# Decays inside a chunk: sums on TensorE and exponentials, or a prefix scan of exponentials on VectorE

## What was changed

The logarithms g stay in rows. ScalarE takes exp(g) of each token straight from the turned rows (`erow`). VectorE masks it (`elater`: exp(g_i) where j < i, else 0) and runs a prefix scan along i: product with `elater` plus the constant `diag`, 1 where i = j. Its output is `decay`, already masked. A second scan at the end of c = 7 gives `fromst`: the product of exp(g) from the chunk's start; the first column of `erow` is moved to `firsts` and zeroed, so that the scan starts anew with each chunk. The two sums on TensorE, the blockwise turns and the mask on VectorE, one of GpSimd's two products and one of ScalarE's two exponentials for each half are gone. The statistics of the next group's x move from c = 3 to c = 2, and beta's rows are turned before g's. The squares and the normalised outputs of the recurrence are kept for 4 chunks (`on` is a ring of 4) and ScalarE waits until the chunk four before is turned.

```diff
@@ _jobs
-        dense += [(name, r, hf) for name in ("grow", "brow") for hf in range(2)]
-        dense += [("decay", r, hf) for hf in range(2)]
+        dense += [(name, r, hf) for name in ("brow", "grow") for hf in range(2)]
         dense += [("l2", r, b, hf) for b in range(2) for hf in range(2)] + [("gateT", r)]
-        dense += [("fromstart", r, hf) for hf in range(2)]
         dense += [("pairs", r, q) for q in range(4)]
@@ gpsimd
-                pool.wait_ge(*copied(g, "decay", 1))
-                pool.tensor_tensor(pmask, decay[:], bc_mid(cst[:, C_UPTO:C_UPTO + C], NCH), ALU.mult) \
-                    .then_inc(mask_ready.sem, 1)
+                pool.wait_ge(decay_ready.sem, decay_ready.at(g, 1))
                 pool.wait_ge(*copied(g, "brow", 1))
                 pool.tensor_tensor(am, decay[:], brow[:], ALU.mult).then_inc(mask_ready.sem, 1)
@@ scalar
+                if g:
+                    act.wait_ge(fromst_ready.sem, fromst_ready.at(g - 1, 1))
                 for hf in range(2):
                     act.wait_ge(*full_of(g, "xsT", hf))
...
                 if c == 3 and g is not None:
                     act.preload_act_table_set("natural_log_exp_and_others")
-                    exp_of(g, "decay", decay)
+                    exp_of(g, "grow", erow)
...
-                if c == 3 and g is not None:
-                    exp_of(g, "fromstart", fromst)
...
-                act.activation(bseq(on, c), bseq(o, c), ACT.Square, scale=VD ** -0.5).then_inc(osq_ready.sem, 1)
+                if p or c >= KEPT:
+                    act.wait_ge(oT_ready.sem, oT_ready.at(p, c + 1 - KEPT))
+                act.activation(on[:, c % KEPT], bseq(o, c), ACT.Square, scale=VD ** -0.5).then_inc(osq_ready.sem, 1)
@@ vector, early
-                if c == 2:
-
-                    for hf in range(2):
-                        dve.wait_ge(*full_of(g, "grow", hf))
-                        dve.transpose(gcol[:, 16 * hf:16 * hf + 16, :], chunks(bank(g, "grow", hf))) \
-                            .then_inc(emptied(g, "grow", hf), 1)
-                    dve.wait_ge(*copied(g, "grow", 0))
-                    dve.wait_ge(*copied(g, "grow", 1))
-                    dve.tensor_tensor(mcum, gcol, bc_mid(cst[:, C_UPTO:C_UPTO + C], NCH), ALU.mult) \
-                        .then_inc(mcum_ready.sem, 1)
-                if c == 3 and after is not None:
+                if c == 2 and after is not None:
                     statistics(after)
+                if c == 3:
+                    decays(g, link)
@@ vector, late
                     invert(g, range(10, HB - 1), link)
+                if c == 7:
+                    from_start(g, link)
+
+            def decays(g, link):
+
+                for hf in range(2):
+                    dve.wait_ge(*copied(g, "grow", hf))
+                link(dve.tensor_tensor(elater, erow, bc_mid(cst[:, C_BEFORE:C_BEFORE + C], NCH), ALU.mult))
+                dve.tensor_tensor_scan(flat(decay[:]), flat(elater), flat(diag[:]), 0.0, ALU.mult, ALU.add) \
+                    .then_inc(decay_ready.sem, 1)
+
+            def from_start(g, link):
+
+                dve.wait_ge(decay_ready.sem, decay_ready.at(g, 1))
+                link(dve.tensor_copy(firsts[:, :, 0], erow[:, :, 0]))
+                link(dve.memset(erow[:, :, 0], 0.0))
+                dve.tensor_tensor_scan(flat(fromst[:]), flat(erow), flat(firsts[:]), 0.0, ALU.mult, ALU.add) \
+                    .then_inc(fromst_ready.sem, 1)
@@ tensor
-                    pe.wait_ge(mcum_ready.sem, mcum_ready.at(g, 1))
-                    sums_of(g, "decay", C_LATER)
...
-                    if g is not None and c == 3:
-                        sums_of(g, "fromstart", C_HEAD)
```

More of the change, by code:

```diff
@@ L69 @@
 BEHIND = 8
+KEPT = 4
 def step_at(r, i, groups):
@@ L227, in build @@
         egend = sb("egend", [P, NCH])
+        firsts = sb("firsts", [P, NCH, C])
+        diag = sb("diag", [P, NCH, C])
         state = sb("state", [P, SEQ, VD])
@@ L233, in build @@
         o = sb("o", [P, NCH, VD])
-        on = sb("on", [P, NCH, VD])
+        on = sb("on", [P, KEPT, SEQ, VD])
         og = sb("og", [P, 2, N])
@@ L251, in build @@
         xin_flat = xin[:, :, :].rearrange("p t d -> p (t d)")
-        xs, gcol = tiles(xin_flat), chunks(rl[:, 0, :])
-        mcum = chunks(hT[:, :])
+        xs = tiles(xin_flat)
+        erow, elater = chunks(hT[:, :]), pmask
         gb = rl[:, :, :].rearrange("p k (t h r) -> p k t h r", h=H, r=C)
@@ L287, in build @@
         act_a = Signal("act_chain_a", 1)
-        dve_a = Signal("dve_chain_a", 48)
+        dve_a = Signal("dve_chain_a", 51)
         dve_b = Signal("dve_chain_b", 2 * NC_SEQ)
@@ L316, in build @@
         kq_ready = Signal("kq_ready", 2)
-        mcum_ready = Signal("mcum_ready", 1)
-        mask_ready = Signal("masked_decay_ready", 2)
+        decay_ready = Signal("decay_ready", 1)
+        fromst_ready = Signal("fromstart_ready", 1)
+        mask_ready = Signal("decay_beta_product_ready", 1)
         at_ready = Signal("at_ready", 4)
@@ L916, in _ @@
                 dve.memset(spare[:, n:n + 1], 0.0).then_inc(s.sem, 1)
+            dve.memset(firsts[:], 0.0)
             dve.memset(spare[:, 15:16], 0.0).then_inc(cst_ready.sem, 1)
@@ L922, in _ @@
             dve.tensor_scalar(wo[:, 1, :], wo_raw[:, 1, :], vecs[:, V_ON1:V_ON1 + 1], None, ALU.mult)
+            dve.tensor_tensor(diag[:], bc_mid(cst[:, C_UPTO:C_UPTO + C], NCH), bc_mid(cst[:, C_BEFORE:C_BEFORE + C], NCH),
+                              ALU.subtract)
             dve.tensor_copy(ident_b[:], ident).then_inc(cst_ready.sem, 1)
@@ L1058, in late, with flat @@
                     invert(g, range(10, HB - 1), link)
+                if c == 7:
+                    from_start(g, link)
+            def flat(t):
+                return t.rearrange("p c i -> p (c i)")
+            def decays(g, link):
[10 more added lines that the diff above has]
+                    .then_inc(fromst_ready.sem, 1)
             def new_hn(g):
@@ L1079, in scale @@
             def scale(p, g):
-                dve.wait_ge(*copied(g, "fromstart", 1))
+                dve.wait_ge(fromst_ready.sem, fromst_ready.at(g, 1))
                 if p is not None:
@@ L1102, in pairs @@
             def pairs(g):
-                dve.wait_ge(mask_ready.sem, mask_ready.at(g, 2))
+                dve.wait_ge(mask_ready.sem, mask_ready.at(g, 1))
                 for q in range(4):
@@ L1110, in pairs @@
                         .then_inc(at_ready.sem, 1)
-                    dve.tensor_tensor(pmask[:, eight, :], pr[:, :, 0:C], pmask[:, eight, :],
+                    dve.tensor_tensor(pmask[:, eight, :], pr[:, :, 0:C], decay[:, eight, :],
                                       ALU.mult).then_inc(emptied(g, "pairs", q), 1)
@@ L1170, in out_mean @@
                 dve.wait_ge(osq_ready.sem, osq_ready.at(p, c + 1))
-                dve.tensor_reduce(oms[:, c::NC_SEQ], bseq(on, c), AX.X, ALU.add).then_inc(oms_ready.sem, 1)
+                dve.tensor_reduce(oms[:, c::NC_SEQ], on[:, c % KEPT], AX.X, ALU.add).then_inc(oms_ready.sem, 1)
             def out_turn(p, c, link):
                 dve.wait_ge(orr_ready.sem, orr_ready.at(p, c + 1))
-                link(dve.tensor_tensor(bseq(on, c), bseq(o, c), bc_last(orr[:, c::NC_SEQ], VD), ALU.mult))
+                link(dve.tensor_tensor(on[:, c % KEPT], bseq(o, c), bc_last(orr[:, c::NC_SEQ], VD), ALU.mult))
                 for v2 in range(2):
-                    ins = dve.transpose(bchunk(og, v2, c), bseq(on, c)[:, :, v2 * 32:v2 * 32 + 32])
+                    ins = dve.transpose(bchunk(og, v2, c), on[:, c % KEPT][:, :, v2 * 32:v2 * 32 + 32])
                 ins.then_inc(oT_ready.sem, 1)
@@ L1366, in slot @@
                     pe.wait_ge(gb_ready.sem, gb_ready.at(g, 1))
-                    for name, kind in (("grow", 0), ("brow", 1)):
+                    for name, kind in (("brow", 1), ("grow", 0)):
                         for hf in range(2):
@@ L1384, in slot @@
                     project(g, c - 4)
[L1386 to L1389, removed]
             def pairs(g):
```

## The program it belongs to

```python
# x: 32 sequences of 256 tokens, 128 features; 4 heads, keys of 32, values of 64
xn = layernorm(x)
h = rmsnorm(layernorm(xn) * ln1_g + ln1_b)
q, k, v = (silu(causal_conv(h @ W)) for W in (Wq, Wk, Wv))   # q, k: l2-normalised
g = -exp(A_log) * softplus(h @ Wa + dt_bias)                 # log of the decay, per token and head
beta = sigmoid(h @ Wb)
for t in range(256):                                         # gated delta rule
    S = S * exp(g_t)
    delta = (v_t - k_t S) * beta_t
    S = S + k_t^T delta
    o_t = q_t S
y = xn + rmsnorm(o) * silu(h @ Wg) @ Wo
attn = gelu(layernorm(y) @ W2 + b2) + y
ffn = shared experts (2) + top 4 of 16 routed experts, gated
out = x + attn + ffn
```

## The kernel as it stood

| | |
|---|---|
| time, median of 3 runs | 1087.69 us (1086.55 to 1091.21) |
| profiled execution: its own time, its span | 1087.77 us, 1086.0 us |
| TensorE matmuls busy | 906.9 us, 84% of the span |
| VectorE busy | 734.0 us, 68% |
| ScalarE busy | 606.1 us, 56% |
| GpSimd busy | 288.2 us, 27% |
| mean granted TensorE clock | 0.911 of full speed |
| chain of work that ended last | TensorE 67%, VectorE 12%, ScalarE 9%, issue 8% |

### One profiled run, no edit

How to read it: one execution, slowest core, us unless ns; L and a number is a source line. 1 busy time by engine, 2 the same in 40 slices (tenths; PEclk the granted TensorE clock), 3 DMA queues, 4 the chain that set the end, 5 groups by cost and what they waited for, 6 DMA issues and landing times.

```text
span 1086.0 us, 43021 instructions
## 1 busy us (share of the span) xinstructions
PE 906.9 (84%) x19112; PEld 646.2 (60%) x19424; DVE 734.0 (68%) x1827; ACT 606.1 (56%) x1071; POOL 288.2 (27%) x380
## 2 busy tenths in 40 slices
PE   1686999878979899879989789788997999889864
PEld 1344666656666676656666466665666666656653
DVE  1567386866778577866778567784777876686451
ACT  3564574556835586464835468254873668333422
POOL 1030014412334212422243123331233422132241
PEclk9788799979999899979998699997999989996996
DMA  3025111430044111440034200441113401341100
GB/s 99 20 75 124 42 41 50 106 88 18 28 118 101 40 38 30 135 101 11 32 83 110 69 22 24 118 99 41 32 34 99 120 12 32 82 118 42 42 23 19
DMA packets 116936, 68.37 MB, mean 63 GB/s; under 512 B 71952, under 2 KB 97808, under 8 KB 116752
## 3 DMA queue, kind: packets, MB, share of 16 engines
q1 hardware_dynamic: 116752, 65.62, 22.6%
HBM read 52.49 MB, written 13.11 MB: 60 GB/s over the span
## 4 chain that ended last, share of the span: by engine, by line
PE 67%; DVE 12%; ACT 9%; issue 8%; DMA 1%; POOL 1%; SPq 0%; DVEq 0%; ACTq 0%; POOLq 0%
PE ps L1307 27%; PE ps L1326 21%; PE ps L1455 11%; DVE conv L935 3%; PE ps L1516 3%; PE ps L1313 2%; ACT raw L831 2%; ACT hid L804 2%; DVE hid L1147 2%; ACT L804 2%; PE ps L1359 1%; PE ps L1354 1%; DVE hn L1066 1%; DVE raw L1217 1%; DVE raw L1218 1%
## 5 line engine op out<-in xcount | busy, mean ns | idle before, releaser
L1455 PEld LDWEIGHTS ps<-wdown,hid 128*128 128x128 f32 x1152 | 160.8, 209 | 76.6 <-issue 61.2
L1455 PE MATMUL ps<-wdown,hid 128*128 128x128 f32 x1152 | 173.1, 299 | 29.4 <-DVE xres L1155 20.8
L1307 PE MATMUL ps<-xnT,wup 128*128 128x512 f32 x288 | 166.5, 662 | 0.0
L552 POOL TENSOR_TENSOR og<-og,ogate 128x128 f32<-128x128 f32 x128 | 80.6, 650 | 184.2 <-DVE og L1178 172.3
L935 DVE SCALAR_TENSOR_TENSOR conv<-raw,vecs,conv 128x1024 f32<-128x1024 f32 x96 | 123.5, 1286 | 3.3 <-ACT conv L648 1.0
L817 ACT ACTIVATE delta<-ps 128x256 f32<-128x256 f32 x64 | 24.3, 380 | 174.3 <-PE ps L1326 174.1
L522 POOL TENSOR_TENSOR omr<-oms,small 128x4 f32<-128x4 f32 x64 | 21.6, 337 | 369.3 <-DVE oms L1171 369.3
L1307 PE MATMUL ps<-hn,wproj 128*128 128x512 f32 x192 | 113.0, 720 | 3.2 <-DVE hn L1066 3.2
L804 ACT ACTIVATE hid<-ps 128x512 f32<-128x512 f32 x144 | 81.0, 597 | 42.6 <-PE ps L1307 42.2
L1147 DVE TENSOR_TENSOR hid<-hid,gates 128x512 f32<-128x512 f32 x128 | 90.0, 711 | 7.9 <-ACT hid L804 7.6
L523 POOL TENSOR_TENSOR orr<-omr,small 128x4 f32<-128x4 f32 x64 | 74.1, 1158 | 5.0
(11 more groups left out here) (152 smaller groups left out, 1897.1 us busy)
## 6 DMA issues: line engine op xcount, KB each, us to landing
gates<-scratch_gate_dram SPq DMA_DIRECT2D x256, 128.0 KB, 3.0
xin<-in_x_dram SPq DMA_DIRECT2D x8, 512.0 KB, 4.4
scratch_a_dram<-raw SPq DMA_DIRECT2D x8, 512.0 KB, 3.9
rl<-scratch_a_dram SPq DMA_DIRECT2D x32, 128.0 KB, 3.4
scratch_t_dram<-raw SPq DMA_DIRECT2D x8, 512.0 KB, 3.3
rl<-scratch_t_dram SPq DMA_DIRECT2D x32, 128.0 KB, 3.7
xres<-in_x_dram SPq DMA_DIRECT2D x8, 512.0 KB, 4.8
out_dram<-xres SPq DMA_DIRECT2D x8, 512.0 KB, 3.9
```

The source lines that it names most:

```text
L552: ins = pool.tensor_tensor(bchunk(og, v2, c), bchunk(og, v2, c), bchunk(ogate, v2, c), ALU.mult)
L1307: pe.matmul(bank(g, *job), lhs, rhs, start=True, stop=True).then_inc(filled(g, *job), 1)
L1455: ins = pe.matmul(ps[:, BANK_Y, t * P:(t + 1) * P], h[:, t * P:(t + 1) * P], wdown[:, m, :], start=(m == 0 and t == 0), stop=(m == BLKS - ...
```

## Forecast, written ahead of the run

TensorE bounds the kernel where the change acts, but waits among TensorE, ScalarE and VectorE decide the gain. Eight rounds times about 0, minus 1 us in the first round, gave 1088 us, range 1073 to 1102.

## On the chip

The edit cost 2.4% of the run time.

The changed kernel takes 1114.44 us (median of 4 runs, 1109.42 to 1121.29) where the kernel before takes 1089.11 us on the same chip: ratio 1.0238, 95% interval 1.0175 to 1.0301. It is slower by some 25 us. The profiled execution took 1116.4 us, with a span of 1114.6 us.

The account below looks back on a forecast made before the run.

Parts of the forecast that it names:

- now empties the bank of the decay rows in the same place: ScalarE's first exponential: its start, set by ScalarE's own queue, keeps its place, so the norm matmuls end where they ended.
- the 1057 us: Whole kernel: about this time if the 32.8 us of removed sums were taken at face value, which the prediction did not expect.
- nothing in their first half: Two sums ahead of the norm matmuls, about 1.8 us a round: gain about 0, as those wait for ScalarE's first exponential.
- 0 to 1 us a round for the second half: Later sums, 1.7 us before the next matmul: really gone, but VectorE's chain to chunk 4's residual limits the gain to this.
- The scan between one and two passes, 1.2 to 2.4 us: VectorE's scan in chunk 3, after waiting for the exponentials and multiplying for 1.2 us: no profile row had its time.
- What it does to chunk 3: Behind multiply and scan, chunk 4's residual lands at 549.1 to 550.5 us, before 550.1 us: gain 0 to 1 us a round.
- A loss of 0.5 to 1.5 us at the end of each round from the second scan: Second scan, 1.4 to 2.6 us with small operations, precedes VectorE's turn of the inverse and the merge; waits hide part.
- the case for a slower time: Two-pass scan, GpSimd's product colliding with VectorE in chunk 3, idle time lowering TensorE's clock: 1.7 us a round, 1101 us; slower 0.35.

## Looking back

### Why the prediction was wrong

The prediction was 1088 us, 1073 to 1102; the kernel took 1114.44 us against 1089.11 us before, ratio 1.0238 (1.0175 to 1.0301). A step, below, is the distance between VectorE's residuals of two successive chunks of the recurrence.

**Main cause: the order of the turns, which the sum left out.** The change turns beta's rows ahead of g's. Four half-width jobs share three PSUM banks, so the last one reuses the bank of the first. That bank used to be emptied by VectorE, which was waiting for it; now ScalarE empties it, behind a table load and two gelus. TensorE waits 1.93 us for it in each of seven rounds, 13.5 us in all, and the step from chunk 2 to chunk 3 of the recurrence grew from 11.5 to 12.7 us, or to some 14.4 us in four rounds in which the granted clock then fell to near its lower level; over the whole kernel this step grew by 15.3 us. With only beta's copy moved to VectorE the changed kernel took 1093.83 us, ratio to before 1.0013 (0.9980 to 1.0046). With only the two turns swapped in the kernel before, that one took 1108.52 us, ratio 1.0147 (1.0093 to 1.0201), with the same 13.5 us of waits. The prediction's sum had no term for the swap, and it said of this rotation that the exponential "now empties the bank of the decay rows in the same place"; it followed the bank of the norms' second matmul and not that of the last turn, two jobs earlier.

**The 32.8 us of sums taken from TensorE would give nothing in their first half: right.** (All of it, taken at face value, would have given 1054.9 us, not the 1057 us that the prediction names.) The norms' matmuls behind them wait for a bank that ScalarE's first exponential frees. In the changed kernel TensorE waits 1.48 us there, and the recurrence's matmuls behind them start 7.48 us behind the residual of chunk 3, against 7.36 us before.

**0 to 1 us a round for the second half: it gave nothing, the lowest of what was said.** With the sums cut to 8 of 512 columns and all else kept, the kernel before took 1090.39 us, ratio 1.0013 (0.9966 to 1.0060), and the steps into and out of chunk 3 stayed at 11.5 and 13.99 us in five of the seven rounds. That run took 23.2 us of the sums' matmuls away, so it also refutes the reading that a kernel with TensorE 84% busy must gain what is taken from TensorE.

**The scan between one and two passes, 1.2 to 2.4 us: within the bounds, 2.29 us. What it does to chunk 3: wrong.** The residual of chunk 4 was to land between 1.0 us sooner and 0.4 us later, which the prediction counted as a gain of 0 to 1 us; the step from chunk 3 to 4 grew from 13.98 to 15.39 us, 11.3 us over the kernel. The exponentials started where they were expected (3.95 us behind the residual of chunk 3, 3.83 us before), and the scan was near its upper bound. What was too small is the rest: from the end of the scan to the end of the residual the prediction has 6.1 to 6.3 us, and it took 7.11 us (558.30 to 565.41 us). VectorE's two scalings take 3.81 us there and not twice 1.22 us, as one of them runs beside GpSimd's product, which now waits for the scan. This collision is not new, and it is not what made the step longer: before, the other scaling met GpSimd's products and the two took 4.35 us. The step is longer because VectorE comes to the update of the state 1.99 us later, behind the scan and what follows it. What it costs in the kernel's time depends on the bank: leaving multiply and scan out brought the changed kernel from 1114.44 to 1100.26 us, ratio 1.0080 (1.0034 to 1.0127), but with beta's rows already on VectorE it brought nothing (1093.83 and 1094.20 us). The two losses do not add.

**A loss of 0.5 to 1.5 us at the end of each round from the second scan: about right in size.** With its small operations the scan took 2.97 us where 1.4 to 2.6 us were said. With beta's rows on VectorE, leaving the second scan out went from 1093.83 to 1089.81 us, some 0.6 us in each of the seven rounds it was left out of, or 1.0 us by the ratios (1.0013 and 0.9951, whose intervals just overlap). The step from the last chunk of a round to the first of the next averaged 39.98 to 40.14 us in the traces of four kernels with the second scan and 38.76 to 39.24 us in those of four without it, about 1.1 us a round. In the one round looked at closely, the stall of 2.94 us that TensorE had had in the merge was gone and covered the loss altogether; on average it did not.

**The clock.** That new idle time lowers TensorE's clock was part of the case for a slower time, by way of chunk 3. The clock fell from 0.911 to 0.887 in the mean, among others right behind the wait in chunk 2; with beta's rows on VectorE it was 0.910. It does not follow each such wait: in the 2.5 us behind it the clock was 0.53 to 0.67 in five of seven rounds here, and 0.54 in two of seven with the turns swapped in the kernel before, where the mean was 0.916. What decides it stays open.

### What to carry to other kernels

When jobs share a small ring of buffers, a new order of the jobs changes who must free each buffer for whom: for each job write down which engine empties the buffer it will reuse, and what that engine has to do first. Work on an engine that is 84% busy can still lie off the path; look for the wait that the freed time would turn into before counting it as gain. Costs that lie in successive stages of a loop with fixed order are not to be added: here one repair took 20.6 us away and another 14.2 us, and both together took 20.2 us.

### What the runs showed of the hardware that was not expected

A scan over 128 x 1024 float32 took 2.29 us in all 16 cases, against 1.23 us for a product of the same size. A product on VectorE with both operands in SBUF took 2.42 us (562.66 to 565.08 us) instead of 1.22 us where it met a product of GpSimd (561.65 to 564.00 us); in the kernel before one took 3.13 us (544.13 to 547.26 us), with GpSimd's products running to 546.18 us. Each was longer than 1.22 us by nearly the time that both engines were at work together (1.20 us of 1.34, 1.91 us of 2.05). The stall inside TensorE's merge (2.94 us before, from 600.05 us) was not there when the merge began 2.07 us later behind the last residual, after 2.40 us in which TensorE stood still until VectorE's turn of the inverse was done. What the stall waits for was not tried. The same idle time of 1.93 us was followed by a granted clock of 0.53 to 0.67 in five rounds of the changed kernel and of 1.00 in two.
